# Grouped attention's inputs tile by tile, and query units in the order of the scores

**Trace summary.** One profiled execution on the slowest core, in us unless ns is written; L12 is line 12 of the kernel. 1 busy time (PEld: TensorE's weight loads), 2 busy tenths in 40 slices (PEclk: granted clock), 3 DMA queues, 4 the chain that ended last, 5 costly groups with the idle time before them and its releaser, 6 DMA issues. The chain is left out here.

```text
span 2309.4 us, 48420 instructions
## 1 busy us (share of the span) xinstructions
PE 2037.1 (88%) x13270; PEld 1628.5 (71%) x13271; DVE 1488.1 (64%) x4550; ACT 1248.9 (54%) x3670; POOL 1040.8 (45%) x1566
## 2 busy tenths in 40 slices
PE   6779999999999999956699999999999996289992
PEld 5657887887888788745577777777777776267771
DVE  3856666666666666647667777777777766833335
ACT  3446666666666566634266666666666664133330
POOL 0233444444444344336455555555555552066661
PEclk9789999999999999987799999999999997599996
DMA  9320000000000000045500000010010015132225
GB/s 260 92 84 1 0 15 10 0 0 23 2 0 14 11 0 0 14 146 180 192 15 18 32 16 18 16 36 14 17 36 16 18 35 191 41 97 88 88 87 205
DMA packets 78547, 122.82 MB, mean 53 GB/s; under 512 B 12770, under 2 KB 57571, under 8 KB 77475
## 3 DMA queue, kind: packets, MB, share of 16 engines
q1 hardware_dynamic: 70914, 101.55, 14.0%
q0 software_dynamic: 7584, 20.72, 2.9%
HBM read 83.05 MB, written 39.19 MB: 53 GB/s over the span
## 5 line engine op out<-in xcount | busy, mean ns | idle before, releaser
L661 POOL TENSOR_SCALAR la_probs<-la_probs,la_inverse 128x512 f32<-128x512 f32 (+3 forms) x512 | 262.8, 532 | 418.2 <-DVE la_inverse L961 418.2
L661 POOL TENSOR_SCALAR ga_probs<-ga_probs,ga_inverse 128x512 f32<-128x512 f32 (+3 forms) x512 | 263.1, 533 | 273.9 <-DVE ga_inverse L961 271.7
L953 DVE CUSTOM_DVE_ANT_0 la_probs<-la_ps_s,mask 128x512 f32<-128x512 f32 (+3 forms) x512 | 240.6, 489 | 210.4 <-PE la_ps_s L725 199.5
L953 DVE CUSTOM_DVE_ANT_0 ga_probs<-ga_ps_s,mask 128x512 f32<-128x512 f32 (+3 forms) x512 | 236.2, 485 | 166.1 <-PE ga_ps_s L725 165.0
L856 ACT ACTIVATE ga_probs<-ga_probs,ga_neg_max 128x512 f32<-128x512 f32 (+3 forms) x512 | 284.8, 556 | 60.9 <-DVE ga_neg_max L953 60.8
L856 ACT ACTIVATE la_probs<-la_probs,la_neg_max 128x512 f32<-128x512 f32 (+3 forms) x512 | 286.1, 559 | 28.9 <-DVE la_neg_max L953 28.8
L725 PE MATMUL la_ps_s<-la_keys,la_qt_hi 128*128 128x512 f32 (+3 forms) x1024 | 261.1, 343 | 9.8 <-DMA la_keys<-scratch_lk 4.8
L725 PE MATMUL ga_ps_s<-ga_keys,ga_qt_hi 128*128 128x512 f32 (+3 forms) x512 | 181.6, 367 | 35.2 <-DVE ga_qt_lo L943 19.0
L740 PE MATMUL ga_ps_t<-ident,ga_probs 128*128 128x128 f32 x1280 | 206.7, 276 | 1.5 <-POOL ga_probs L661 0.5
L648 POOL TENSOR_TENSOR ga_q_tok<-ga_rot_a,ga_rot_b 128x512 f32<-128x512 f32 x128 | 163.9, 1280 | 89.6 <-DVE ga_rot_b L936 88.0
L740 PE MATMUL la_ps_t<-ident,la_probs 128*128 128x128 f32 x1280 | 202.8, 273 | 1.6 <-POOL la_probs L661 0.7
(11 more groups left out here) (306 smaller groups left out, 5259.9 us busy)
## 6 DMA issues: line engine op xcount, KB each, us to landing
ga_keys<-scratch_fk SPq DMA_DIRECT2D x34, 256.0 KB, 2.6
scratch_fk<-w SPq DMA_DIRECT2D x8, 1024.0 KB, 4.8
w_lo<-in_L_ffn_w SPq DMA_DIRECT2D x8, 1024.0 KB, 10.8
w_lo<-scratch_expert_rows SPq DMA_DIRECT2D x3, 2048.0 KB, 12.7
ga_q_src<-scratch_fq SPq DMA_DIRECT2D x5, 1024.0 KB, 4.9
ga_values<-scratch_fv SPq DMA_DIRECT2D x34, 128.0 KB, 2.0
lw_raw_o<-in_L_attn_o_w SPq DMA_DIRECT2D x8, 512.0 KB, 9.1
x_res<-in_L_attn_hidden_states SPq DMA_DIRECT2D x2, 2048.0 KB, 20.3
```

What stands on the lines that cost most here:

```text
L661: last = nc.gpsimd.tensor_scalar(pr, pr, inverse[k % P_RING][:, c:c + 1], 1.0, ALU.mult, ALU.mult)
L953: nc.vector.tensor_tensor_reduce(out=probs[k % P_RING][:, P_OFF[q]:P_OFF[q] + nk], in0=ps_s[(3 * k + n) % 2][:, col:col + nk], in1=mask[:, ...
```

**Timings so far.**

| what | value |
|---|---|
| time, median of 3 (lowest to highest) | 2318.57 us (2310.7 to 2319.82) |
| the profiled execution's own time, its span | 2311.17 us, 2309.4 us |
| busy share of TensorE, VectorE, ScalarE, GpSimd | 88%, 64%, 54%, 45% |
| mean granted clock of TensorE | 0.943 |
| latent attention's last addition to `x_res` | starts at 999.88 us |
| first query matmul of grouped attention | 1137.37 us |

**Computes.**

```python
def ffn(x):                                   # called with layernorm(x); the result is added to x
    h = rms(x, ln_w)
    q = (h @ wq).reshape(B, S, 32, 64)
    k = (h @ wk).reshape(B, S, 8, 64)
    v = (h @ wv).reshape(B, S, 8, 64)
    q, k = rope(q, k)
    k, v = repeat(k, 4, axis=2), repeat(v, 4, axis=2)
    scores = where(causal, einsum('bqhd,bkhd->bhqk', q, k) / 8, -1e30)
    o = einsum('bhqk,bkhd->bqhd', softmax(scores), v).reshape(B, S, 2048)
    x = x + o @ wo
    ...                                       # experts on rms(x, ff_ln_w)
```

**Patch.**

`ffn_inputs` becomes a pipeline over the 16 tiles: each engine, in each step, does the tile that its stage has reached, with two or three buffers for each intermediate and banks of their own for transposed rows, keys, values and transposed keys. Keys are no longer doubled: two key heads are transposed together into 128 partitions, split at full height into `hi` and `lo`, and four stores per two tiles place the quarters. The mean square of a normalised row is worked out from its variance, four tiles in one GpSimd instruction, in place of a ScalarE pass over the row. The weights are split in pieces of 512 columns, one beside each tile. The copy of `x_res` to HBM moves into latent attention, one batch element at a time. The last stores of `ffn_inputs` are handed on as `pending`, and only the loads that overwrite their source wait for them. In both attentions the query units are made in the order of tiles 3, 0, 2, 1, and each of the three score units waits only for the query units that it uses.

```diff
+TILE_OF_UNIT = [3, 0, 2, 1]
...
+            def save_rows(b):
+                sp.wait_ge(added, b * (2 * BODY) + (2 * BODY + 1))
+                rows = x_res[:].rearrange("p (b j) d -> p b j d", b=B)[:, b]
+                sp.dma_start(a.scratch["x1"].rearrange("p (b j) d -> b p j d", b=B)[b], rows).then_inc(x_saved, 16)
+
+            for sem, value in a.pending:
+                sp.wait_ge(sem, value)
             for out, src in a.extra:
                 sp.dma_start(out, src).then_inc(extra_done, 16)
 
-            with sp.Fori(0, B) as b:
-                next_b = sp.snap((b + 1) & (B - 1))
-                done = sp.snap(b * (BODY * ROUNDS))
-                if latent:
+            if latent:
+                with sp.Fori(0, B - 1) as b:
+                    next_b = sp.snap(b + 1)
+                    done = sp.snap(b * (BODY * ROUNDS))
                     load_queries(next_b, done + BODY * ROUNDS)
                     sp.wait_ge(scored, done * 3 + 3 * BODY * ROUNDS)
                     load_keys(0, next_b, 0)
                     sp.wait_ge(valued, done + BODY * ROUNDS)
                     load_values(0, next_b, 0)
-                else:
+                    save_rows(b)
+                save_rows(B - 1)
...
-                    last = nc.tensor.matmul(bank[:, 0:4 * a.width], q_src[:, slot, P * (u % 4):P * (u % 4) + P],
+                    last = nc.tensor.matmul(bank[:, 0:4 * a.width], q_src[:, slot, P * TILE_OF_UNIT[u % 4]:P * TILE_OF_UNIT[u % 4] + P],
                                             wt[:, nxt, u // 4, :], start=(n == 0), stop=(n == len(q_weights) - 1))
...
+                if k % 4 == 0:
+                    pe.wait_ge(q_lo_done, heads + (k + (1, 3, 4)[n] + 1))
                 if n == 0 and k % 4 == 0:
-                    pe.wait_ge(q_lo_done, heads + (k + 4 + 1))
...
-                j = u % 4
+                j = TILE_OF_UNIT[u % 4]
...
+        raw_kv = room[:, 1, 0:CHUNK].rearrange("p (k n) -> p k n", k=KT)
...
+        h = [sb(f"h{r}", [P, D]) for r in range(3)]
+        ht_hi, ht_lo = ([sb(f"ht_{n}{r}", [P, KT, U, P], F32R) for r in range(2)] for n in ("hi", "lo"))
+        rot_a, rot_b = ([sb(f"rot_{n}{r}", [P, KVH, DR]) for r in range(2)] for n in "ab")
+        k_tok = [sb(f"k_tok{r}", [P, KVH, HD]) for r in range(3)]
+        v_tok = [sb(f"v_tok{r}", [P, KVH, U, HD]) for r in range(2)]
+        v_tok.append(room[:, 0, 0:CHUNK].rearrange("p (g u n) -> p g u n", g=KVH, u=U))
+        K_SLOTS = 3
+        k_part = [room[:, 1, CHUNK * r:CHUNK * r + CHUNK].bitcast(F32R).rearrange("p (o x u n) -> p o x u n", o=2, x=PAIRS, u=2) for r in range(2)]
+        k_part.append(sb("k_part", [P, 2, PAIRS, 2, P], F32R)[:])
+        ps_x, ps_k, ps_v, ps_t = ([ctx.enter_context(nc.psum_tensor(f"fi_ps_{n}{u}", [P, 512], F32)) for u in range(2)] for n in "xkvt")
...
+            def store_keys(two):
+                b, half = two // 2, two % 2
+                to = scratch["k"][b].rearrange("(x e) p (f s) -> e f p x s", e=2, f=2)
+                sp.wait_ge(k_lo_done, 2 * (two + 1))
+                for o in range(2):
+                    for e in range(2):
+                        sp.dma_start(to[e, half][64 * o:64 * o + 64],
+                                     k_part[two % K_SLOTS][64 * e:64 * e + 64, o].bitcast(F32).rearrange("p x u n -> p x (u n)"))\
+                            .then_inc(k_stored[two % K_SLOTS], 16)
+
+            for b in range(B):
+                if 0 < b < 3:
+                    sp.wait_ge(w_lo_done, NT * b)
+                    sp.dma_start(raw[:, b - 1].rearrange("p (m n) -> p m n", n=D), wo[b - 1]).then_inc(raw_loaded[b - 1], 16)
+                store_queries(b)
+                if b:
+                    store_keys(2 * b - 1)
+                store_values(b)
+                store_keys(2 * b)
+                if b == 2:
+                    sp.wait_ge(q_stored[0], 32)
+                    sp.wait_ge(v_stored[0], 16)
+                    sp.wait_ge(k_stored[0], 64)
+                    sp.wait_ge(k_stored[1], 64)
+                    following.load_first(sp, hbm["rope_ffn"], scratch["q_src"][0], [scratch["k"][0, c] for c in range(2)],
+                                         [scratch["v"][0, c] for c in range(2)])
+            store_keys(2 * B - 1)
+            sp.wait_ge(k_stored[2], 64 * 2)
+            for r in range(2):
+                sp.wait_ge(v_stored[r], 16 * (2 - r))
+                sp.wait_ge(q_stored[r], 32 * 2)
...
+            def norms(b):
+                four = slice(U * b, U * b + U)
+                wait_alone(pool, mean_var, U * (b + 1), passed)
...
+            def add_rotated(g):
+                pool.wait_ge(rotated, g + 1)
+                if g >= 3:
+                    pool.wait_ge(k_turned, g - 2)
+                nc.gpsimd.tensor_tensor(k_tok[g % 3][:], rot_a[g % 2][:], rot_b[g % 2][:], ALU.add).then_inc(added, 1)
+
+            norms(0)
+            for g in range(TILES):
+                if g % U == 0 and g < TILES - U:
+                    norms(g // U + 1)
+                add_rotated(g)
...
+            for s in range(-1, TILES + 2):
+                for g in tile(s + 1):
+                    turn_rows(g)
+                if s == 0:
+                    pe.wait_ge(kv_lo_done, 1)
+                for g in tile(s):
+                    project(g)
+                for g in tile(s - 2):
+                    turn_keys(g)
...
+            for s in range(-1, TILES + 3):
+                for g in tile(s - 1):
+                    copy_values(g)
+                for g in tile(s - 3):
+                    keys_hi(g)
+                for g in tile(s + 1):
+                    rows_hi(g)
+                for g in tile(s):
+                    weights_hi(g)
...
+            def keys_lo(g):
+                two = g // 2
+                dve.wait_ge(k_hi_done, g + 1)
+                part_of = k_part[two % K_SLOTS]
+                nc.vector.tensor_tensor(part_of[:, 1, :, g % 2, :], ps_t[g % 2][:].rearrange("p (x n) -> p x n", x=PAIRS),
+                                        part_of[:, 0, :, g % 2, :].bitcast(F32), ALU.subtract).then_inc(k_lo_done, 1)
...
+            statistics(0)
+            nc.vector.tensor_tensor(wkv[1][:], raw_kv, wkv[0][:].bitcast(F32), ALU.subtract).then_inc(kv_lo_done, 1)
+            for g in range(2):
+                normalize(g)
+            for g in range(2):
+                rows(g)
+            for s in range(-1, TILES + 3):
+                for g in tile(s - 1):
+                    rotate(g)
+                for g in tile(s - 3):
+                    keys_lo(g)
+                for g in tile(s + 1):
+                    rows_lo(g)
+                for g in tile(s + 3):
+                    normalize(g)
+                    rows(g)
+                if (s + 1) % U == 0 and s < TILES - U - 1:
+                    statistics((s + 1) // U + 1)
+                for g in tile(s - 1):
+                    weights_lo(g)
+
+        return [(v_stored[2], 16), (k_stored[0], 64 * 3), (k_stored[1], 64 * 3)]
...
+                pending = ffn_inputs(nc, Sems(nc, ctx, "fi"), hbm, x_res, x_saved, ident, exponent, w_hi, w_lo, room, ffn_scratch, grouped_tiles)
```

More of the change, by code:

```diff
@@ L622, in _ @@
                     load_values(0, next_b, 0)
-                else:
+                    save_rows(b)
+                save_rows(B - 1)
+            else:
+                with sp.Fori(0, B) as b:
+                    next_b = sp.snap((b + 1) & (B - 1))
+                    done = sp.snap(b * (BODY * ROUNDS))
                     with sp.Fori(0, ROUNDS - 1) as r:
@@ L1040, in ffn_inputs @@
         rope = sb("rope", [P, 2, NT, DR])
[L1041 to L1053, removed]
+        stats, mv = sb("stats", [P, TILES, 6]), sb("mv", [P, TILES, 2])
@@ new lines, in ffn_inputs @@
+        var_eps, rstd, part, ms, ms_eps, rms = (sb(n, [P, TILES]) for n in ("var_eps", "rstd", "part", "ms", "ms_eps", "rms"))
+        h = [sb(f"h{r}", [P, D]) for r in range(3)]
[3 more added lines that the diff above has]
+        v_tok = [sb(f"v_tok{r}", [P, KVH, U, HD]) for r in range(2)]
@@ L1071, in _ @@
             wq = hbm["L0_ffn_wq"].rearrange("(k p) n -> k p n", p=P)
+            for k in range(2):
+                sp.dma_start(raw[:, k], wq[k]).then_inc(raw_loaded[k], 16)
             wo = hbm["L0_ffn_wo"].rearrange("(k m p) n -> k p m n", k=2, p=P)
[L1073 to L1096, removed]
@@ L1117, in rms_norm @@
[L1117 to L1126, removed]
@@ L1128, in add_rotated @@
-            def add_rotated(tiles, base):
-                for u in tiles:
-                    pool.wait_ge(rotated, base + (u + 1))
-                    nc.gpsimd.tensor_tensor(k_tok[:, u], twice(rot_a[:, u % 2]), twice(rot_b[:, u % 2]), ALU.add).then_inc(added, 1)
-            layer_norm(0)
-            rms_norm(0)
-            with pool.Fori(0, B - 1) as i:
-                base = pool.snap(i * U)
-                layer_norm(base + U)
-                add_rotated((0, 1), base)
```

(106 more changed lines are left out.)

205 lines of the change are left out of this document (80 added, 125 removed).

**Estimate beforehand.** The stage before grouped attention was taken as bound by its batch order, with VectorE becoming the limit; 37 us there and 9 us in grouped attention's scores made 46 us, for 2272 us (2252 to 2293).

**After the run.** Change in run time: -2.7%.

The median went from 2319.2 to 2253.41 us (2251.51 to 2257.18): a ratio of 0.9725, 95% interval 0.9699 to 0.975, 65.8 us less. The spans of the two profiled executions differ by 60.5 us (2309.4 to 2248.9 us). The profiled execution of the kernel before was one of its faster ones, so the spans differ by less than the medians. The table puts the difference of the spans to stretches, read from the starts of instructions in the two traces.

A forecast was written before the change was run, and what follows sets the result against it.

The forecast's parts named there:

- The stage's size: Stage preparing grouped attention: waits hidden behind other tiles, VectorE the limit, grouped attention starting near 1100 instead of 1137 us, 37 us earlier.
- VectorE's part was put at 77: Same stage: VectorE runs without gaps from about 1012 us, with some 5 of its 82 us done by then.
- fill, drain and hand over: Same stage: about 11 us on top of VectorE's 77 us, now that the last stores are no longer awaited.
- a wait of TensorE for rows: Same stage, old kernel: TensorE waits 19.6 us for normalised rows, to be hidden behind other tiles.
- The strongest objection: Same stage: TensorE's 79.3 us become up to 122 at low clock, stores and collisions eat the rest, new waits cost 5 us: 2324 us.
- the latent attention has no such wait to lose: Latent attention: no wait of the scores for the fourth query unit there, so no gain counted.
- 9 us for grouped attention: Grouped attention's scores: the 19.0 us of waits for the fourth query unit go, part comes back elsewhere, 9 us counted.
- The idea that VectorE's masking or GpSimd's scaling would take half of it back: Grouped attention: one of these should take back part of the 19.0 us of score waits, leaving 9 us of gain.
- VectorE's work was put at 82 us: Stage preparing grouped attention: VectorE's 93.2 us fall to about 82, as 32 half-height subtractions become 16, taking away 11 us.

The follow-up runs named there:

- one variant: The new kernel with the pipeline of the stage before grouped attention drained after every four tiles: stage 105.1 us, median 2257.54 us, ratio 0.9723.

**Why the prediction was right on the stage and too small in sum.**

The forecast was 2272 us (2252 to 2293), made of 37 us in the stage that prepares grouped attention and 9 us in grouped attention's scores; the measured time is 2253.41 us, at the edge of that range. The gain of 65.8 us has two main causes. The stage between the two attentions fell from 137.5 to 98.4 us, 39.1 us, by undoubled keys, norms of four tiles at once and the pipeline of single tiles together. And the first score of four heads no longer waits for all four of their query units: with the old order of units and one wait for all four put back and all else as in the new kernel, latent attention took 873.4 us instead of 864.6 and grouped attention 787.3 instead of 770.5, which is 25.6 of the 27.8 us that the two attentions lost.

- **The stage's size was right, in part by luck.** Forecast: tiles overlap, VectorE becomes the limit, 37 us less. Measured: 39.1 us less, VectorE busy for 69.3 of the 73 us of pipeline. But the pipeline took 73.0 us where VectorE's part was put at 77, and the part without any work on a compute engine behind it took 13.6 us where 11 were allowed to fill, drain and hand over: the two misses offset each other.
- **What made it, step by step.** In the old kernel, undoubled keys alone brought the stage from 137.5 to 124.8 us; norms of four tiles at once on top of them brought it to 114.6 us; the order by tiles, with its buffers and the handed-on stores, makes up the rest to 98.4 us. So 12.7, 10.2 and 16.2 us, added in this order. The forecast put most of it to overlap and named the norms only as a wait of TensorE for rows. VectorE waited for GpSimd in small pieces: a norm of one tile on GpSimd, 0.72 us of waiting on VectorE, a row, the next norm, and the last key's rotation behind them all.
- **Overlap across batches is a small part.** Draining the new pipeline after every four tiles costs 6.7 us of stage time in the trace, too little to show in the whole times, whose intervals overlap. What overlap within four tiles, the weights in pieces and the moved copy of `x_res` have in the remaining 16.2 us was not separated.
- **Stores no longer awaited:** counted as part of the hand-over. Awaiting them again costs 3.1 us. The end of the stage is still 13.6 us in which only DMA engines work, at a busy share of 1.00; the last eight key stores take 9.89 us to issue. From the start of the last key subtraction to the first query matmul it was 6.4 us in the old kernel and is 14.3 us now; it is 8.9 us when the pipeline is slowed by draining.
- **The strongest objection, that single tiles would keep TensorE at the low clock and that finer stores and collisions would eat up the gain (2324 us), didn't come true as a whole.** The granted clock rose from 0.76 to 0.84 over the stage, and is 0.92 in the pipelined part, a mix of its levels of 1.2 and 2.4 GHz that lies nearer the upper one; TensorE was busy for 62.2 of those 73 us, against 76.3 of 116.7 us before. The finer stores did cost: with undoubled keys alone in the old kernel, the time from the last key subtraction to grouped attention rose from 6.4 to 10.2 us.
- **The step that failed: "the latent attention has no such wait to lose".** It lost 9.9 us, and 8.8 of them came back with the old order and its one wait. The trace of the old kernel charged TensorE's matmuls there with 1.2 us of waiting for query units, and the forecast read only that row. The weight loads of the same scores held the rest, as idle time for which the profile shows no releaser (issue): 30.9 us before, 18.6 after, 30.9 with the old order put back. The Trainium skill ("TensorE: Matmul & The Clock Gate", section "Architectural detail: the array is 16× 32×32, not 1× 128×128") says that TensorE's queue can pull weight loads ahead of matmuls in flight. The traces fit this as far as a wait ahead of the scores costs idle time of the weight loads even where the matmuls hardly wait; that the wait keeps the loads from being pulled ahead is a reading that no run shows by itself.
- **The term that was too small: 9 us for grouped attention.** 17.9 us came, 16.8 of them from the waits for query units. The 19.0 us of waits by the matmul rows went altogether, and the weight loads' issue time fell from 34.7 to 13.0 us; against that, the wait of the value matmuls for transposed probabilities rose from 4.8 to 11.4 us. The idea that VectorE's masking or GpSimd's scaling would take half of it back was wrong: masking held TensorE up for 16.2 us before and 15.5 us after, scaling for 0.5 us both times.
- **Order or wait?** With the new order but one wait for all four units, the attentions took 873.4 and 788.7 us, as with the old order. The order by itself gains nothing; it lets the first score wait for less.
- VectorE's work was put at 82 us and is 73.9: besides the halved subtractions, the normalisations and normalised rows take 19.6 us where they took 26.4. That less of GpSimd's work runs beside them fits this: with every key addition done twice the rows alone took 9.6 us more.

**What to carry to other kernels.**

Wait for the piece that the next instruction reads, and make the pieces in the order in which they are read; look for the price of a coarse wait in the weight loads' idle time too, not only in the matmuls'. When two engines hand single small results back and forth in the middle of a batch (a norm, a row, a norm), work the small results out for the whole batch ahead of it. Before a pipeline is made faster, look at what the transfers at its end need, and at how long their issue takes when they are cut finer: here the end of the stage took back 5.4 of the 12.1 us that one variant changed.

**What the runs showed of the hardware.**

- VectorE and GpSimd held each other up in instructions that read and write SBUF, in the old kernel with undoubled keys. A normalised row of 128x256 takes 0.48 us alone and 1.48 us when GpSimd's addition of 1.26 us has started 0.07 us before it. The same addition took 3.24 us when it started 0.16 us after a VectorE subtraction of 2.27 us. In the new kernel with the addition done twice, the rows' mean went from 591 to 1190 ns. The Trainium skill ("SBUF — State Buffer", section "SBUF: two separate sides") says that a VectorE instruction with two SBUF inputs and a GpSimd instruction that reads SBUF share a pair of ports, which whichever starts first holds for its whole length while the other is blocked. The trace agrees: the row ends 0.29 us after the first addition has ended, and the second addition 1.13 us after the subtraction.
- A subtraction at half height (64 partitions, 512 elements) took 694 ns, one at full height (128 partitions) 678 ns, so splitting two key heads together halved the time.
- On GpSimd a power of 128x1 took 556 ns and of 128x4 1007 to 1129 ns, so four tiles at once cost about half of four single ones.
- With all DMA engines busy, the issue of one key store of 256 KB took 1.24 us of SyncE's time (9.89 us for eight, at a DMA busy share of 1.00). In the old kernel a key store of 1024 KB took 0.38 us to issue at the end of the stage, where the share over the last 9.4 us was 0.67. Whether the form of the stores or the busier DMA engines make the difference was not separated.
